# Scores from two float32r parts in row tiles, stacks loaded by POOL, and the reciprocal of the row sums as a power on POOL

**Trace summary.** How to read it: one execution, slowest core, us unless ns; L and a number is a source line. 1 busy time by engine, 2 the same in 40 slices (tenths; PEclk the granted TensorE clock), 3 DMA queues, 4 the chain that set the end, 5 groups by cost and what they waited for, 6 DMA issues and landing times. The chain is left out here.

```text
span 1914.7 us, 35084 instructions
## 1 busy us (share of the span) xinstructions
PE 1679.4 (88%) x9776; PEld 890.3 (46%) x9888; DVE 1405.0 (73%) x2269; ACT 1290.6 (67%) x3634; POOL 559.3 (29%) x837
## 2 busy tenths in 40 slices
PE   5589889889989989988998997887199999999997
PEld 3223233233323323323332331212199999999997
DVE  1488999989989889998998989997344444444443
ACT  2499989989989998998999999997011111111111
POOL 5141152235135125222513512212312222222222
PEclk8899999999999999999999999999599999999999
DMA  5915414432521541343253143112612222222222
GB/s 154 224 33 139 123 54 113 124 90 77 160 83 51 143 137 51 112 128 90 67 169 82 50 128 104 45 67 104 246 31 36 38 35 36 36 36 39 36 36 28
DMA packets 124985, 169.16 MB, mean 88 GB/s; under 512 B 14320, under 2 KB 102256, under 8 KB 124816
## 3 DMA queue, kind: packets, MB, share of 16 engines
q1 hardware_dynamic: 102064, 136.77, 25.4%
q0 software_dynamic: 13344, 17.90, 5.6%
q10 hardware_dynamic: 9408, 12.58, 1.8%
HBM read 117.96 MB, written 49.24 MB: 87 GB/s over the span
## 5 line engine op out<-in xcount | busy, mean ns | idle before, releaser
L660 ACT ACTIVATE w_all<-scores,negmax 128x512 f32<-128x512 f32 (+1 forms) x1664 | 1120.8, 717 | 57.6 <-DVE negmax L811 49.4
L811 DVE TENSOR_REDUCE negmax<-scores 128x2 f32<-128x1024 f32 (+1 forms) x832 | 1001.1, 1216 | 115.1 <-PE scores L550 110.0
L550 PE MATMUL scores<-q_stack,w_all 128*128 128x512 bf16 (+1 forms) x1552 | 480.1, 387 | 137.8 <-ACT w_all L660 120.9
L563 PE MATMUL acc<-w_all,vz 128*32 128x512 f32 (+1 forms) x3328 | 447.9, 611 | 11.0 <-POOL vz L935 9.4
L550 PEld LDWEIGHTS scores<-q_stack,w_all 128*128 128x128 bf16 (+1 forms) x1664 | 113.6, 100 | 615.1 <-ACT w_all L660 486.9
L660 ACT ACTIVATION_READ_ACCUMULATOR w_all<-scores,negmax 128x1 f32 (+1 forms) x1664 | 393.0, 236 | 0.0
L1129 ACT ACTIVATE hidden<-ps_hidden 128x512 f32<-128x512 f32 x142 | 84.8, 597 | 429.5 <-PE ps_hidden L1092 429.5
L935 POOL TENSOR_TENSOR vz<-w_all,rz 128x68 f32<-128x68 f32 (+1 forms) x416 | 125.2, 301 | 840.1 <-DVE rz L797 827.2
L1092 PEld LDWEIGHTS ps_hidden<-rows_t,w_sb 128*128 128x128 f32 x2272 | 266.7, 193 | 5.8 <-DVE rows_t L1156 1.7
L1092 PE MATMUL ps_hidden<-rows_t,w_sb 128*128 128x128 f32 x2272 | 267.5, 276 | 1.3 <-DVE rows_t L1156 1.3
L1105 PE MATMUL ps_y<-w_sb,hidden 128*128 128x256 f32 x1136 | 256.8, 379 | 0.0
(11 more groups left out here) (134 smaller groups left out, 1007.5 us busy)
## 6 DMA issues: line engine op xcount, KB each, us to landing
w_all<-k_parts SPq DMA_DIRECT2D x256, 200.1 KB, 3.3
q_stack<-q_parts SPq DMA_DIRECT2D x256, 64.0 KB, 3.1
w_all<-in_ctx_t SPq DMA_DIRECT2D x8, 1601.0 KB, 6.9
k_parts<-parts SPq DMA_DIRECT2D x42, 300.0 KB, 2.8
w_all<-in_w ACTq DMA_DIRECT2D x12, 1024.0 KB, 11.7
rows<-routed SPq DMA_DIRECT2D x71, 129.0 KB, 2.1
q_parts<-parts SPq DMA_DIRECT2D x14, 384.0 KB, 2.8
k_parts<-parts SPq DMA_DIRECT2D x14, 300.8 KB, 3.4
```

The lines of the kernel that those rows point to most:

```text
L550: mm = pe.matmul(scores[0:r, 2 * (u % SLOTS) + j % 2, :], k_stack[:, g, j, lt * P:lt * P + r], q_stack[:, g, j, :], start=True, stop=True)
L563: mm = pe.matmul(acc[32 * j:32 * j + 32, :], vz[0:r, s % RING, j, :], probs[0:r, s % RING, j, :], start=(lt == 0), stop=(lt == LT - 1))
L660: e = act.activation(probs[0:r, s % RING, j, :], scores[0:r, 2 * (u % SLOTS) + j % 2, :], ACT.Exp, bias=negmax[0:r, u % 4, j % 2:j % 2 + 1 ...
L811: dve.tensor_reduce(negmax[0:r, u % 4, :], scores[0:r, 2 * (u % SLOTS):2 * (u % SLOTS) + 2, :], AX.X, ALU.max, negate=True).then_inc(negma ...
```

**Starting point.**

- median of 3 runs: 1915.68 us (1912.47 to 1916.65)
- the profiled execution, its span: 1916.48 us, 1914.7 us
- TensorE matmul busy: 1679.4 us (88%)
- VectorE busy: 1405.0 us (73%)
- ScalarE busy: 1290.6 us (67%)
- POOL busy: 559.3 us (29%)
- mean granted TensorE clock: 0.97

**Task.**

```python
# B, N, L, D, H = 8, 512, 1601, 256, 16; DH = 16
qh = heads(layernorm(x) @ Wq.T)                  # (B, H, N, DH)
kh, vh = heads(ctx @ Wk.T), heads(ctx @ Wv.T)    # (B, H, L, DH)
s = einsum('bhnc,bhlc->bhnl', qh * D ** -0.5, kh)
a = softmax(s, axis=2)                           # over the 512 queries
a = a / sum(a, axis=-1)                          # over the 1601 keys
x = x + tanh(g_xattn) * (merge(einsum('bhnl,bhlc->bhnc', a, vh)) @ Wo.T)
# experts: top 2 of 8 by a router, gelu(x @ w1[e]) @ w2[e], weighted and added
x = x + tanh(g_ffn) * moe(layernorm(x))
```

**Modification.** Q and K are now split into two float32r parts, the high part by ScalarE and the rest by VectorE, without POOL's two passes. The four products of parts take 64 rows for a head, so two heads lie one above the other in the 128 rows, and each score matmul contracts over one half of them. The stacks are loaded by DMAs issued on POOL, 32 a batch, a pair at a time at fixed steps. The reciprocal of the row sums is taken on POOL as a power of -1, and the products with V run three steps behind in place of two. The loop over the middle batches is unrolled.

```diff
-K_PART = (0, 0, 0, 1, 1, 1, 2, 2)
-Q_PART = (0, 1, 2, 0, 1, 2, 0, 1)
+LAG = 3
+PARTS = 2
+K_PART = (0, 0, 1, 1)
+Q_PART = (0, 1, 0, 1)
+PAIR = 2 * DH
+PAIRS = H // 2
+SIDE = P // 2
+LOAD_AT = (30, 34, 40, 1)
+FIRST_LOAD_AT = (-BLOCKS, 1, 5, 9)
...
-    with eng.Fori(1, B - 2) as b:
+    for b in range(1, B - 1):
         run(Iteration(b))
-    run(Iteration(B - 2))
...
# TensorE
-                    mm = pe.matmul(scores[0:r, 2 * (u % SLOTS) + j % 2, :], k_stack[:, g, j, lt * P:lt * P + r],
-                                   q_stack[:, g, j, :], start=True, stop=True)
+                    rows, pair = slice(SIDE * (j % 2), SIDE * (j % 2 + 1)), (g * GH + j) // 2
+                    mm = pe.matmul(scores[0:r, 2 * (u % SLOTS) + j % 2, :], k_stack[rows, pair, lt * P:lt * P + r],
+                                   q_stack[rows, pair, :], start=True, stop=True)
...
-                    if s >= 2 and it.cur:
-                        weigh(it.b, s - 2)
+                    if s >= LAG and it.cur:
+                        weigh(it.b, s - LAG)
...
# VectorE
-                    dve.scalar_tensor_tensor(out=resid[:, at % 2, 0:n], in0=bank(it, name, i)[:, 0:n],
-                                             scalar=D ** -0.5 if name == "q" else 1.0, in1=parts_of(it, c)[:, 0, 0:n],
+                    dve.scalar_tensor_tensor(out=parts_of(it, c, at)[:, 1, 0:n], in0=bank(it, name, i)[:, 0:n],
+                                             scalar=D ** -0.5 if name == "q" else 1.0, in1=parts_of(it, c, at)[:, 0, 0:n].bitcast(F32),
...
-                dve.wait_ge(exp_done, b * UNITS + 2 * s + 2)
-                dve.reciprocal(rz[0:r, s % RING, :], z[0:r, s % RING, :]).then_inc(rz_ready, 1)
...
# POOL
+                pool.wait_ge(exp_done, b * UNITS + 2 * s + 2)
+                pool.tensor_tensor(rz[0:r, s % RING, :], z[0:r, s % RING, :], minus_one[0:r, :], ALU.pow).then_inc(rz_ready, 1)
                 pool.wait_ge(rz_ready, b * STEPS + s + 1)
...
+            def load_stacks(b, g, blocks):
...
+                if blocks[0] == 0:
+                    parts_are_stored(b, g * KC // G)
+                    wait(pool, scores_ready, ((b - 1) * STEPS + (g + 1) * LT) * 2)
+                for blk in blocks:
+                    rows = slice(blk, P, BLOCKS)
+                    pool.dma_start(q_stack[rows, pairs, :], q_parts_dram[b % 2, Q_PART[blk], heads, :].rearrange(
+                        "(h c) n -> c h n", c=PAIR)).then_inc(stack_in[g], 16)
+                    pool.dma_start(k_stack[rows, pairs, :], k_parts_dram[b % 2, K_PART[blk], heads, :].rearrange(
+                        "(h c) n -> c h n", c=PAIR)).then_inc(stack_in[g], 16)
...
-                        pool.tensor_tensor(parts_of(it, c)[:, 2, 0:n], resid[:, at % 2, 0:n], parts_of(it, c)[:, 1, 0:n],
-                                           ALU.subtract).then_inc(parts_ready, 1)
...
-                        pool.tensor_tensor(parts_of(it, c)[:, 1, 0:n], resid[:, at % 2, 0:n], zero[:, 0:1].to_broadcast([P, n]),
-                                           ALU.add).then_inc(middle_ready, 1)
```

More of the change, by code:

```diff
@@ L27 @@
 F32 = mybir.dt.float32
-BF16 = mybir.dt.bfloat16
+F32R = mybir.dt.float32r
 I32 = mybir.dt.int32
@@ L65 @@
 LOADS = 16 * 2 * BLOCKS
+FIRST_STORES = 16 * CHUNKS // KC
 FILL_AT = {
-    2: ("next", "k", 0), 3: ("tail", "o_turn", 3), 4: ("next", "k", 1), 5: ("tail", "attn_turn", 1),
+    2: ("next", "k", 0), 3: ("next", "k", 1), 4: ("tail", "o_turn", 3), 5: ("tail", "attn_turn", 1),
     6: ("tail", "out_proj", 0), 7: ("next", "k", 2), 8: ("tail", "out_proj", 1), 9: ("next", "k", 3),
@@ L205, in under @@
         def under(weights, at, shape, dt=F32):
-            n = int(np.prod(shape)) * (2 if dt == BF16 else 4) // 4
+            n = int(np.prod(shape))
             names = " ".join("abcdef"[0:len(shape)])
@@ L210, in under @@
                 f"p ({names}) -> p {names}", **{"abcdef"[i]: n for i, n in enumerate(shape)})
-        k_stack = under(w1_all, 0, [G, GH, L], BF16)
-        ctx_sb = under(w1_all, G * GH * L // 2, [KC, L])
+        k_stack = keep["k_stack"]
+        ctx_sb = under(w1_all, PAIRS * L, [KC, L])
         probs = under(w2_all, 0, [RING, GH, N])
         v_ones = under(w2_all, RING * GH * N, [2, LT, H, DH + 1])
-        q_stack = sb("q_stack", [P, G, GH, N], BF16)
+        q_stack = sb("q_stack", [P, PAIRS, N], F32R)
         vz = sb("vz", [P, RING, GH, 32])
@@ L221, in attention_and_routing @@
         routed_rows = sb("routed_rows", [P, 2, NT, ROW])
-        parts = sb("parts", [P, 2, 3, N], BF16)
-        resid = sb("resid", [P, 2, N])
+        parts = sb("parts", [P, 2, PARTS, N], F32R)
         o_acc = sb("o_acc", [P, N])
@@ L247, in attention_and_routing @@
         minus_half = sb("minus_half", [P, NT])
+        minus_one = sb("minus_one", [P, GH])
         prob = sb("prob", [P, 3, NT, E])
@@ L272, in attention_and_routing, with as_parts, parts_of @@
         row_f = sb("row_f", [P, NBLK])
-        first_parts = under(w2_all, 0, [CHUNKS, 3, N], BF16)
-        def parts_of(it, c):
-            return first_parts[:, c] if it.first else parts[:, c % 2]
+        def as_parts(tile, names):
+            return tile.rearrange(f"p {names} -> p ({names})").bitcast(F32R)
+        rows_flat = as_parts(routed_rows[:, :, :, :], "a t c")
+        homes = ([under(w2_all, 3 * GH * N + i * PARTS * N, [PARTS * N], F32R) for i in range(2)] +
+                 [rows_flat[:, i * PARTS * N:(i + 1) * PARTS * N] for i in range(2)] +
+                 [as_parts(attn[:, :, :], "t c"), as_parts(attn_t[:, :, :], "k n"), as_parts(row_t[:, :, :], "k n"),
+                  as_parts(x2[:, :, :], "t c")] +
+                 [as_parts(parts[:, i, :, :].bitcast(F32), "s n") for i in range(2)])
+        first_parts = [home.rearrange("p (s n) -> p s n", s=PARTS) for home in homes]
+        def parts_of(it, c, at):
+            return first_parts[at] if it.first else parts[:, c % 2]
         def bank(it, name, i):
@@ L306, in attention_and_routing @@
         high_ready = sem("high_ready")
-        middle_ready = sem("middle_ready")
-        parts_ready = sem("parts_ready")
         parts_stored = [sem(f"parts_stored_{i}") for i in range(2)]
+        first_stored = [sem(f"first_stored_{i}") for i in range(KC)]
         stats_done = sem("stats_done")
@@ L340, in attention_and_routing @@
         block = ctx.enter_context(nc.Block())
-        EARLY_W1 = (G - 1) * (GH * L // 2) // (KC * HID)
+        GROUP_K = PAIRS // G * L
+        EARLY_W1 = (G - 1) * GROUP_K // (KC * HID)
         N_WEIGHTS = 4
@@ L352, in store_parts @@
                 b = it.b
-                sp.wait_ge(parts_ready, (b + 1) * CHUNKS + (FIRST_ORDER if it.first else ORDER).index(c) + 1)
+                at = (FIRST_ORDER if it.first else ORDER).index(c)
+                m = c if c < KC else (c - KC) // KCHUNK
+                stored = first_stored[m] if it.first else parts_stored[c % 2]
+                sp.wait_ge(fill_taken, it.made("q", c) if c < KC else it.made("k", c - KC))
                 if c < KC:
-                    sp.dma_start(q_parts_dram[(b + 1) % 2, :, c * P:(c + 1) * P, :].rearrange("s p n -> p s n"),
-                                 parts_of(it, c)[:, :, :]).then_inc(parts_stored[c % 2], 16)
+                    sp.dma_start(q_parts_dram[(b + 1) % 2, :, m * P:(m + 1) * P, :].bitcast(F32).rearrange("s p n -> p s n"),
+                                 parts_of(it, c, at)[:, :, :].bitcast(F32)).then_inc(stored, 16)
                 else:
-                    m, i = (c - KC) // KCHUNK, (c - KC) % KCHUNK
+                    i = (c - KC) % KCHUNK
                     n = KCOLS[i + 1] - KCOLS[i]
[L360 to L370, removed]
+                    sp.dma_start(k_parts_dram[(b + 1) % 2, :, m * P:(m + 1) * P, KCOLS[i]:KCOLS[i + 1]].bitcast(F32).rearrange("s p n -> p s n"),
+                                 parts_of(it, c, at)[:, :, 0:n].bitcast(F32)).then_inc(stored, 16)
             def load_x(it):
@@ L390, in first @@
                     if at == EARLY - 1:
-                        for half in range(2):
-                            sp.wait_ge(parts_stored[half], (EARLY + 1 - half) // 2 * 16)
-                        load_stacks(0, 0)
                         load_x(it)
                 load_ctx(it)
[L397 to L400, removed]
             def run(it):
@@ L427, in run @@
                         wait_apart(sp, rows_ready, 2 * b, passed_sp)
+                    else:
+                        sp.wait_ge(first_stored[KC - 1], FIRST_STORES)
                     sp.dma_start(x2[:, :, :], x_rows[b]).then_inc(x2_loaded, 16)
@@ L431, in run @@
                 if it.next:
-                    stores = CHUNKS // 2 * 16
                     store_parts(it, 0)
[L434 to L437, removed]
                     store_parts(it, 1)
[L439 to L442, removed]
                 if it.ahead:
@@ L446, in run @@
                     for e in range(EARLY_W1):
```

(73 more changed lines are left out.)

6 lines of the change are left out of this document (removed).

**After the run.** Run time stayed within half a per cent, down by 0.34%.

The kernel takes 1908.57 us, the median of six runs (1905.26 to 1909.75), against 1915.99 us before (1912.47 to 1916.65): a ratio of 0.9966 with a 95% interval of 0.9954 to 0.9977, so 7.4 us less. The profiled spans are 1903.5 and 1914.7 us, 11.2 us apart; the profiled execution after is the fastest of its six.

What follows compares the result with a forecast made beforehand. It took ScalarE as the limit in attention, VectorE right behind: 5 us a batch times 8 is 40 us won, less about 10 us for late POOL steps, giving 1885 us, range 1845 to 1940, chance 0.64 for faster.

Steps and rivals of the forecast that it cites:

- some 5 us a batch won back out of 10.8: Attention: of ScalarE's 10.8 us idle per batch, some 5 us would be won back, 40 us over 8 batches.
- The third step of lag: Products with V: covers most of the 1.34 us of a power and a product, not all where two DMAs are issued.
- 9 us a batch off VectorE: Attention: reciprocals leave VectorE, about 52 x 0.168 = 9 us a batch, taking it from 145 to some 137 us.
- Scores no worse: Score matmuls: two heads in separate row halves may overlap; counted only that TensorE gets no worse.
- POOL fits: Attention: POOL goes from 57 to about 124 of 162 us a batch, which fits on average.
- The 10 us set aside for that: Attention: about 10 us taken off the 40 us gain for steps in which POOL is late.
- the rival in which steps with DMA issues cost 77 us: Attention: 16 POOL steps a batch cost 0.6 us or more each, 77 us, giving about 1950 us; slower had chance 0.28.
- Experts untouched: Experts, after the attention: the change leaves them as they are, with no gain or loss counted.

**Why the prediction was right or wrong.**

The prediction said faster, 1885 us within 1845 to 1940 us. The kernel takes 1908.57 us, against 1915.99 before. The direction held and the range did, but by luck: the gain is a quarter of the 31 us forecast, and it comes from places that the prediction did not name.

**The main cause.** What was won has to do with queues and the loop, not with the arithmetic. In batch 0, the first of the eight, ScalarE waits 15.0 us in the kernel before for a store that stands behind 48 stack loads in the sync engine's queue; the change takes the loads off that queue, and batch 0 falls from 171.1 to 156.9 us. With only the first stores moved ahead of those loads, the kernel before took 1902.2 us, 14.0 us less. With only the loop over the middle batches unrolled, the kernel before took 1904.7 us, 11.5 us less: its batches 1 to 6 fell from 955.8 to 942.1 us, 157.0 us each. Each of the two gives more than the whole change does; the two together were not run. The rest of the change takes most of that back: batches 1 to 6 take 952.3 us with it, 10.2 us more than with the loop unrolled alone, and the way from the last exponential to the experts' first transposition 69.4 us in place of 60.2.

Of the 10.2 us, 6.9 came with two small parts of the change: with the loop unrolled, the products with V three steps behind and the projections at steps 3 and 4 swapped, but all else as before, batches 1 to 6 took 949.0 us and the kernel 1910.3 us. An estimate from the batches closes the account: the lag (the third step) and the swap cost 6 x 0.92 = 5.5 us where TensorE's granted clock is 1.00, the new arithmetic and loads then win 6 x 0.69 = 4.1 us, and the stretches of the kernel after in which TensorE is granted 1.2 in place of 2.4 GHz cost 8.9 us, the sum of what its other five batches take over its one batch without such a stretch.

**The step that failed: "some 5 us a batch won back out of 10.8".** Batches 1 to 6 won back 3.5 us together, 0.6 us a batch, and the unrolled loop is in that. The step took ScalarE's idle time in one stretch of 162 us for a steady wait on VectorE. The stretch held a turn of the loop and two half-clock stretches: the longer of the two batches that it cuts took 161.65 us, with the loop unrolled 157.0. ScalarE was busy 150.2 us of those 157.0, so the idle time to be had was 6.8 us, not 10.8. Of that the new arithmetic took 0.7 us: the one batch of the kernel after with the clock at 1.00 throughout takes 157.24 us, the old arithmetic with the same lag and fill order, and with the loads by the sync engine, 157.94. In the stretch of 162 us ScalarE still waits 6.0 us for the maximum, 7.5 before, and the maximum 14.9 us for scores, 14.3 before; in the whole kernel ScalarE's wait for the maximum is 43.2 us, 49.4 before. The score matmuls themselves wait for ScalarE's exponentials, 10.7 us in the stretch and 9.5 before, which may be why shorter scores did not shorten the wait for them; no run tested that.

**Terms put at nothing.** The unrolled loop had no term: alone it is worth 13.7 us in batches 1 to 6. The third step of lag was counted only as cover for POOL: with the swap of two projections that came with it, it costs 0.9 us a batch. And no term stood for TensorE's clock.

**A term that was mis-sized: 9 us a batch off VectorE.** Taking 52 x 0.168 us for the reciprocals counts their whole spans, which overlap the maxima in the trace. VectorE's busy time fell by 2.8 us a batch (144.7 with the loop unrolled, 141.9 after). With the reciprocal put back on VectorE alone the kernel took 1915.7 us: moving it is worth 7.2 us there, 1.7 us in each of batches 1 to 6. Those batches then had twelve half-clock stretches in place of six; between batches with two stretches each, the difference is 0.6 us (160.4 and 159.8).

**Scores no worse: right, and no gain.** A pair of score matmuls takes 0.50 us from its first start to its last end, 0.60 before, as the two row halves overlap. What followed was not a gain. With the bf16 scores and the loop unrolled no stretch at 1.2 GHz is left in batches 1 to 6, and one with the lag of three added; the kernels with float32r scores have 6 to 12 such stretches. In the kernel after the five batches that have one or two take 158.4 to 159.8 us, the one without 157.2. That the scores bring the stretches is not shown, as no run changed them alone. The Trainium skill, page "TensorE: Matmul & The Clock Gate", section "Loop structure matters more than you think", says "Whether your matmuls stay warm is determined by **your loop nest**" and sets matmuls back to back against a nest that waits for a DMA between them. In this case the nest stayed as it was and only the turn of the loop over its batches went: the unrolled kernel had 157.0 us a batch at a clock of 1.00 where the loop had up to 161.65 us and 0.98, which agrees as far as the loop goes. But a thin schedule is not the whole of it: with TensorE equally busy ahead of them (3.22 and 3.23 of 6 us) one batch started at full clock and the next at half, and transposes added into the thin steps did not keep the clock up, the kernel took 1918.0 us with them. What decides the stretches was not settled.

**POOL fits: right, with a term too large.** The power was priced at 1.04 us and takes 1.02. A DMA issue was priced at 1 us from indirect DMAs and takes 0.60 us, so POOL is busy some 107 us a batch, not 124. It is not late: the products with V wait 2.5 us for it in the whole kernel, 9.4 before. The 10 us set aside for that, and the rival in which steps with DMA issues cost 77 us, did not come. What POOL does cost came at the end of the attention.

**Experts untouched: right for the experts (528.8 us, 529.0 before), wrong for the way there.** POOL's drain at the end of the attention takes 10.51 us, 5.37 before. With the stacks loaded by the sync engine again it took 5.37 us, so the DMAs issued on POOL are its cause. The Trainium skill, page "DMA: Bandwidth & Descriptors", section "SWDGE vs HWDGE vs iDMA", says that descriptors of DMAs issued on GpSimd are computed by software on its cores; the trace shows POOL busy with each issue for 0.57 to 0.60 us, and what the drain works through no run here shows. Most of the other 4 us are POOL's power behind the last exponential, 1.04 us that nothing covers, and an output projection at half clock (3.78 us for a half of it that took 1.99).

**What to carry to other kernels.**

Cut the trace at the repeats of the work before taking idle time from a stretch: the odd first repeat and the turn of the loop can hold all that is to be won, and an engine's idle time in a window is then not a steady wait. In a queue that carries both stores that free buffers and loads for later, put the stores first; look at what stands ahead of a late DMA before changing the arithmetic. A step of lag that is added as cover has a price of its own. When work moves to an engine with slack, read what that engine still has to finish at the end of the stage, and whether TensorE keeps its clock.

**What the runs showed of the hardware that was not expected.**

POOL's drain at the end of a block grows with the DMAs it issued: 5.37 us in five kernels with 65 of them and 10.51 us in three with 321, although all that was waited for had landed.

Unrolling a loop of five turns over five engines gave 13.7 us in batches 1 to 6 and took away the five half-clock stretches there, four of which began within 2.5 us of the start of a batch. A batch with a turn and no such stretch was 2.1 us longer than without the turn (159.1 and 157.0).

A half-clock stretch of 3.4 us cost its batch 1.2 to 1.4 us (158.4 to 158.6 against 157.2 us in the kernel after), and two kernels with all else equal but the engine of a small operation differed by a factor of two in their number (6 and 12, in one execution each).
